# Router logits of a mixture-of-experts block: tokens stationary, the router's 16 columns moving

**Trace summary.** How to read it: one execution, slowest core, us unless ns; L and a number is a source line. 1 busy time by engine, 2 the same in 40 slices (tenths; PEclk the granted TensorE clock), 3 DMA queues, 4 the chain that set the end, 5 groups by cost and what they waited for, 6 DMA issues and landing times. The chain is left out here.

```text
span 660.2 us, 11305 instructions
## 1 busy us (share of the span) xinstructions
PE 649.0 (98%) x4061; PEld 561.4 (85%) x4061; DVE 452.5 (69%) x1263; ACT 242.7 (37%) x519; POOL 119.9 (18%) x197
## 2 busy tenths in 40 slices
PE   9999999999999998999999999999999999999998
PEld 5787888978888897999998998878888978889788
DVE  6977586667746557876867867857676765866553
ACT  5423232332333324444445434343233232323321
POOL 1203041241104203321221302101011010110100
PEclk9999999999999999999999999999999999999999
DMA  7470020000000000000000000000100000000001
GB/s 249 154 229 1 1 80 17 1 0 0 0 0 1 1 0 1 1 1 1 1 2 0 3 0 1 1 1 1 33 1 32 7 25 32 0 32 0 32 1 65
DMA packets 17019, 16.72 MB, mean 25 GB/s; under 512 B 1744, under 2 KB 16464, under 8 KB 16976
## 3 DMA queue, kind: packets, MB, share of 16 engines
q1 hardware_dynamic: 15600, 14.33, 6.8%
q10 hardware_dynamic: 1376, 1.84, 0.8%
HBM read 11.96 MB, written 4.19 MB: 24 GB/s over the span
## 5 line engine op out<-in xcount | busy, mean ns | idle before, releaser
L304 PE MATMUL s<-xt_hi,gu_hi 128*128 128x512 f32 x384 | 124.1, 404 | 0.0
L304 PE MATMUL s<-xt_lo,gu_hi 128*128 128x512 f32 x384 | 121.0, 395 | 0.1
L304 PE MATMUL s<-xt_hi,gu_lo 128*128 128x512 f32 x384 | 120.6, 395 | 0.0
L584 DVE TENSOR_TENSOR moe_gu<-moe_sg,s 128x512 f32<-128x512 f32 x96 | 65.7, 684 | 77.6 <-PE s L304 46.8
L498 ACT ACTIVATE moe_h_hi<-moe_hid 128x512 fp32r<-128x512 f32 x96 | 60.7, 632 | 155.2 <-DVE moe_hid L590 154.4
L733 PE MATMUL q<-dn_hi,moe_h_hi 128*128 128x256 f32 x384 | 110.0, 286 | 1.7 <-DVE x L600 0.9
L733 PE MATMUL q<-dn_hi,moe_h_lo 128*128 128x256 f32 x384 | 107.9, 281 | 0.0
L733 PE MATMUL q<-dn_lo,moe_h_hi 128*128 128x256 f32 x384 | 107.7, 281 | 0.0
L304 PEld LDWEIGHTS s<-xt_lo,gu_hi 128*128 128x128 f32 x384 | 72.0, 188 | 17.8 <-DVE xt_lo L237 0.4
L304 PEld LDWEIGHTS s<-xt_hi,gu_lo 128*128 128x128 f32 x384 | 72.0, 187 | 17.6
L304 PEld LDWEIGHTS s<-xt_hi,gu_hi 128*128 128x128 f32 x384 | 68.3, 188 | 15.3 <-issue 0.5
(11 more groups left out here) (203 smaller groups left out, 1058.4 us busy)
## 6 DMA issues: line engine op xcount, KB each, us to landing
x<-in_x SPq DMA_DIRECT2D x7, 512.0 KB, 3.6
out<-x SPq DMA_DIRECT2D x7, 512.0 KB, 2.9
moe_raw_gu<-in_wq SPq DMA_DIRECT2D x3, 512.0 KB, 8.3
moe_raw_gu<-in_proj SPq DMA_DIRECT2D x3, 512.0 KB, 6.0
wq_proj<-in_w_down SPq DMA_DIRECT2D x1, 768.0 KB, 9.9
moe_raw_gu<-in_w_gate ACTq DMA_DIRECT2D x1, 640.0 KB, 5.9
moe_raw_gu<-in_w_up ACTq DMA_DIRECT2D x1, 640.0 KB, 7.9
wk<-in_wk SPq DMA_DIRECT2D x1, 512.0 KB, 3.9
```

Source lines behind the costliest of these rows:

```text
L304: last = self.nc.tensor.matmul(out, self.w[a][:, k, block_of], b[:, par, k, :], start=i == 0, stop=i == len(terms) - 1)
L584: nc.vector.tensor_tensor(gu[:, fb % 2, :], sg[:, fb % 2, :], up_ps[fb % 2], ALU.mult).then_inc(gu_done, 1)
```

**Timings so far.**

| what | value |
|---|---|
| time, median of 3 runs | 662.31 us |
| profiled execution, its own time | 662.04 us |
| its span in the profile | 660.2 us |
| PE (TensorE matmul) busy | 649.0 us, 98% |
| PEld (TensorE weight load) busy | 561.4 us, 85% |
| DVE (VectorE) busy | 452.5 us, 69% |
| ACT (ScalarE) busy | 242.7 us, 37% |
| POOL (GpSimd) busy | 119.9 us, 18% |
| granted clock of TensorE, as a share of full speed | 1.0 |

**Task.**

```python
def moe_forward(x, w_gate_router, w_gate_proj, w_up_proj, w_down_proj):   # 8 experts, F = 96
    scores = jnp.einsum('bsd,ed->bse', x, w_gate_router)
    topk_scores, topk_idx = jax.lax.top_k(scores, 2)
    topk_probs = jax.nn.softmax(topk_scores, axis=-1)
    weights = jnp.sum(topk_probs[..., None] * jax.nn.one_hot(topk_idx, E, dtype=x.dtype), axis=-2)
    gate = jnp.einsum('bsd,efd->bsef', x, w_gate_proj)
    up = jnp.einsum('bsd,efd->bsef', x, w_up_proj)
    hidden = jax.nn.silu(gate) * up
    return jnp.einsum('bsef,edf,bse->bsd', hidden, w_down_proj, weights)

x = x + 0.5 * moe(layernorm(x))
x = x + attention(layernorm(x))
x = x + 0.5 * moe(layernorm(x))
```

**Modification.** The tokens' tile (128 features x 128 tokens) becomes the stationary operand and the router's 16 columns the moving one, so that each of the four token tiles gets four matmuls (high and low term, two blocks of features) that write tokens x 16 into the place in PSUM that the transposes wrote. The copy by ScalarE, the four transposes per chunk, the buffer `lg_t` and two semaphores are gone.

```diff
@@ Prep
-    def logits_out(self, act, c, bank):
-        act.wait_ge(self.lg_made, c + 1)
-        self.nc.scalar.activation(self.buf["lg_t"][:, :], bank[0:2 * E, :], ACT.Copy).then_inc(self.lg_t_done, 1)
...
         pe.wait_ge(self.xt_lo_done, KD * (c + 1))
         terms = [(k, self.buf[xt]) for xt in ("xt_hi", "xt_lo") for k in range(KD)]
-        for i, (k, xt) in enumerate(terms):
-            last = self.nc.tensor.matmul(bank[0:2 * E, :], self.w["rt"][:, k, :], xt[:, par, k, :],
-                                         start=i == 0, stop=i == len(terms) - 1)
-        last.then_inc(self.lg_made, 1)
-
-    def logits_by_token(self, pe, c, bank, waited=False):
-
-        if not waited:
-            pe.wait_ge(self.lg_t_done, c + 1)
         for t in range(CT):
-            last = self.nc.tensor.transpose(bank[:, t * 2 * E:(t + 1) * 2 * E], self.buf["lg_t"][:, t * P:(t + 1) * P],
-                                            self.consts["ident"][0:2 * E, 0:2 * E])
+            for i, (k, xt) in enumerate(terms):
+                last = self.nc.tensor.matmul(bank[:, t * 2 * E:(t + 1) * 2 * E], xt[:, par, k, t * P:(t + 1) * P],
+                                             self.w["rt"][:, k, :], start=i == 0, stop=i == len(terms) - 1)
         last.then_inc(self.lg_tok_made, 1)
@@ moe_phase, TensorE's chunk
                 if not last:
                     prep.logits(pe, c + 1, 1 - par, misc_ps)
                 gate(c, par, 3)
-                if not last:
-                    pe.wait_ge(prep.lg_t_done, c + 2)
                 up(c, par, 3)
-                if not last:
-                    prep.logits_by_token(pe, c + 1, misc_ps, waited=True)
                 hidden(c, par, 4)
```

More of the change, by code:

```diff
@@ L95, in prep_buffers @@
         "xt_hi": sb("xt_hi", [P, 2, KD, CN], F32R), "xt_lo": sb("xt_lo", [P, 2, KD, CN], F32R),
-        "lg_t": sb("lg_t", [2 * E, CN]), "lg": sb("lg", [P, CT, E]),
+        "lg": sb("lg", [P, CT, E]),
         "top": sb("top", [P, CT, 8]), "top_i": sb("top_i", [P, CT, 8], U32), "top_f": sb("top_f", [P, CT, 2]),
@@ L116, in __init__ @@
         self.xt_made, self.xt_hi_done, self.xt_lo_done = sem("xt_made"), sem("xt_hi_done"), sem("xt_lo_done")
-        self.lg_made, self.lg_t_done, self.lg_tok_made = sem("lg_made"), sem("lg_t_done"), sem("lg_tok_made")
+        self.lg_tok_made = sem("lg_tok_made")
         self.gap_done, self.th_done, self.prob_done = sem("gap_done"), sem("th_done"), sem("prob_done")
@@ L518, in chunk @@
                 silu(c, 2)
-                if not last:
-                    prep.logits_out(act, c + 1, misc_ps)
                 hi(c, par, 2)
@@ L537, in _ @@
                 weight_high(GATES_READY)
-                prep.logits_out(act, 0, misc_ps)
                 silu(0, 0)
@@ L550, in _ @@
                 silu(0, 4)
-                prep.logits_out(act, 1, misc_ps)
                 hi(0, 0, 3)
@@ L786, in _ @@
                                                        2 * KD: [(wlow, UP0_READY)]}).then_inc(up_made, 1)
-                prep.logits_by_token(pe, 0, misc_ps)
                 product(gate_ps[1], slice(P, 2 * P), 0, {0: [(whigh, GATES_READY)],
@@ L803, in _ @@
                 gate(0, 0, 5)
-                prep.logits_by_token(pe, 1, misc_ps)
                 up(0, 0, 5)
@@ L1133, in _ @@
             for g in range(STEPS + 1):
-                if g == STEPS - 1:
-                    prep.logits_out(act, 0, prep_bank)
                 if early(g) and g + AHEAD < STEPS:
@@ L1384, in _ @@
                     prob_transposes(g - 1)
-                if g == STEPS - 1:
-                    prep.logits_by_token(pe, 0, prep_bank)
                 if g % 2 and g + 1 < STEPS:
```

**Outcome.** New time over old: 1.0093, so slower.

The kernel after takes 668.32 us (median of 4 runs, 667.71 to 669.77) against 662.36 us before: ratio 1.0093, interval 1.0076 to 1.0111, so 6.0 us slower (5.0 to 7.4 by the interval). The profiled execution is the one of 669.77 us (span 668.0 us). Its clock was granted at half speed (1.2 of 2.4 GHz) from 13.7 to 17.1 us, which made the matmuls of that stretch 1.5 us later, and its warm-up matmuls (they run while the first data arrive) ended 0.7 us later than in the kernel before, so its own time is not used for sums.

What follows compares the result with a forecast made beforehand. TensorE, 98% busy, was taken to bound the kernel: a new block of 1.95 us against the old 1.47, 0.48 more, sixteen times is 7.7 us, giving 670 us (range 663.5 to 681).

Steps and rivals of the forecast that it cites:

- What the change removes: Router block, per chunk: four 512-column matmuls 0.93 us plus transposes with gaps 0.54, together 1.47 us; ScalarE's copy releases nothing.
- What the change adds: Router block, per chunk: 16 load-and-matmul pairs, fifteen steps of 0.11 us (1.7 us) plus 0.25 at the end, 1.95 us.
- That nothing else moves TensorE: Outside the block: less ScalarE work and VectorE's earlier choice of two experts release nothing TensorE waits for; no gain.
- The way to the other side: Router's small matmuls run at the old transposes' 0.067 us step: block 1.25 us, kernel 659 us; faster by over 0.2%: 0.1.
- The slow side: Router's 16-column matmuls don't overlap the next load: 0.03 to 0.06 us more per pair, 678 to 685 us; no separate chance.

**Why the kernel got slower, and where the prediction was right and wrong.**

**Main cause.** TensorE is busy for 98% of the span and the router's matmuls stand in its unbroken stream, so their own length counts. With the tokens stationary, a chunk needs 16 loads of 128 columns for matmuls of 16 columns, and a pair lasts as long as its load, 0.112 us. The block costs 1.78 us per chunk, where the four matmuls of 512 columns, their four transposes and the gaps cost 1.47. Over 16 chunks that is 5.0 us of the 6.0 us by which the kernel got slower (668.32 against 662.36 us). It was shown by changing one size at a time: with only 64 of 128 token columns loaded the step fell to 0.058 us and the kernel took 656.98 us; with 128 moving columns instead of 16 the step and the time stayed (668.41 us).

The Trainium skill says, in "TensorE: Matmul & The Clock Gate", section "LDWEIGHTS (loading the stationary operand)", that a load's time goes with its columns at 1.2 per ns. The traces of the router's float32r loads agree in the slope: the recorded load took 138 ns with 64 columns and 192 ns with 128, 54 ns for 64 columns, or 0.84 ns each. By that rule 128 columns take 107 ns, an estimate; the step between pairs, 112 ns, is near it, the recorded length of 192 ns is not. The old float32 transposes don't follow it: their loads, 128 columns wide too, came 62 to 83 ns apart.

**What the change removes: right.** The forecast gave the transposes and their gaps 0.54 us a chunk. Lining up the matmuls of the two traces gives 0.44 + 0.10. It gave the copy by ScalarE nothing, and nothing is gained where the copy was.

**What the change adds: mis-sized.** The forecast took 15 steps of 0.11 us between the 16 pairs and 0.25 us at the end, 1.95 us per chunk. The step was right (0.112). But the second matmul came only 0.03 us after the first, as its load didn't hold it up, and the last gap was 0.11 us, a plain step, and not the transposes' 0.15. Measured: 1.78 us, so 0.17 us a chunk or 2.7 us in all too much. The net cost was forecast as 7.7 us and was 5.0.

**That nothing else moves TensorE: this step failed, with small effect.** The forecast said that TensorE waits for nothing which the lighter ScalarE or the earlier logits release, which held for gains. It overlooked the other direction: TensorE now has 0.54 us less work between the choice of experts and the chunk's end, VectorE and GpSimd have as much as ever, and the down products reach VectorE's last low half (the low float32r term of the hidden layer's last block, which they read) before it is done. In three chunks of the first MoE they start 0.49, 0.49 and 0.54 us late, 1.5 us together. Behind them stands GpSimd. In two of the chunks its sums of the attention's head weights (two additions, 5.26 us) hold VectorE's low half up, 1.63 us instead of 0.69, until 0.55 us past their end. With those sums shrunk to four columns both waits were gone and the kernel took 666.94 us. In the third, the first MoE's last chunk, another operation of GpSimd (2.38 us) does it, until 0.55 us past its end; the kernel before waited 0.8 us there already. With VectorE's order changed alone, so that it made the low half first, that one ran ahead of GpSimd and its wait was gone (666.59 us), while the other two waits stayed. With the old matmuls kept and only copy and transposes left out the same waits came (655.68 us, 6.9 us less than before and not the 8.6 that the transposes cost). On the other side TensorE got back 1.0 us in the first MoE's second chunk, where it had waited for VectorE before and now comes later: 0.39 for the additions of the products to x (a wait of 0.9 us before and 0.5 after), 0.33 for a low half (it ended at 36.80 us in the kernel before, the down products, due at 36.65, began at 36.86) and 0.25 for the normalised tokens of the next chunk (done at 41.33, their transposes began at 41.39; now nothing waits at either place).

The Trainium skill says, in "SBUF — State Buffer", section "SBUF: two separate sides", that a VectorE operation with two inputs in SBUF and a GpSimd operation that reads SBUF take turns at a shared pair of ports, whole instructions at a time. The trace agrees: the low half reads two SBUF tiles, and it ended 0.55 us behind GpSimd's additions both when VectorE asked for it at 95.71 us, with the additions ending at 96.79, and when it asked more than a microsecond earlier in the additions' course (92.91, additions ending at 95.08).

**The sum.** 5.0 + 1.5 - 1.0 = 5.5 us, measured 6.0 (5.0 to 7.4 by the interval). The forecast of 670 us lay 1.7 us too high: 2.7 us too much for the net cost of the blocks, 0.5 us too little for the waits, and 0.5 us that no trace places. That the last two make up for part of the first is luck; the direction and most of the size come from the block's length, as forecast.

**The rivals.** The way to the other side was that the float32r loads might run at the old transposes' step of 0.067 us. They didn't: loads of 128 columns took 137 ns for a transpose and 192 for float32r, and the steps were 0.067 and 0.112 us. What makes the difference, the type, the transpose or its 16 rows instead of 128, no run separates. The slow side, a small matmul that holds the next load back by 0.03 to 0.06 us a pair, didn't show either: the step was 0.112 us with 16 and with 128 moving columns.

**What to carry to other kernels.**

When the operands of a matmul are swapped to save a transpose, count the columns that must be loaded against those that move: 2,048 loaded columns cost more here than 64 loaded, 2,048 moving and four transposes, because in every float32r form measured a pair lasted as long as the longer of its load and its stream. Moving columns behind a 128-column float32r load are free up to 128 at least, which can be used. And where an engine at 98% loses work, look at what the others had ready only just in time: with one of the 16 pairs left, 4.4 of the 26.9 us that TensorE saved came back, 3.5 of them in five waits.

**What the runs showed of the hardware.**

A float32r load costs per column about what two moving columns do: the step was 0.112 us for 128 loaded columns and 0.058 us for 64, with 16 or 128 columns moving, while 512 moving columns cost 0.234 us. A load for a float32 transpose, also 128 columns, is recorded at 137 to 140 ns against 188 to 192 ns. A single small pair between two 512-column products costs 0.03 us and 0.07 us of lateness behind it; its load ran during the product before.

VectorE's two-input operation was drawn out from 0.69 to 1.63 us next to GpSimd's 128x1024 additions, and asking for it earlier made it longer (2.73 us) and not sooner done than 0.55 us behind them. All four low halves that took over 0.8 us in the trace of the kernel before (0.82 to 1.89 us), and all four in that of the kernel after, ended 0.54 to 0.55 us behind a two-input operation of GpSimd on 128x1024.

The clock fell to half once in a trace, at 13.7 us, 0.3 us behind the first block of 16-column matmuls (11.64 to 13.35 us); TensorE had been busy for 12.07 of the 12.20 us up to 13.5. The mean granted clock was 0.997 in 3 of the 12 executions of the kernels that have the whole block with 16 moving columns (the kernel after, the one with VectorE's order changed, the one with the shrunk sums); these three took 1.5 to 2.1 us more than the medians of their kernels. In all 31 recorded executions of the other kernels it was 1.0. Whether the block brings the fall on is not shown.
